# A four-layer graph network on one core: one own edge per node is left out of the gathers and its table row is added by VectorE from SBUF

## The chip, the cores and the metric

One of the eight cores of a Trainium2 chip runs the whole program. The metric is the device time of one execution in microseconds (us). The engines are TensorE (PE, with its weight loads PEld), VectorE (DVE), ScalarE (ACT), GpSimd (POOL) and SyncE (SP, which here only issues DMAs).

## What is computed

There are N = 3125 nodes with 256 numbers each and E = 53125 edges, sorted by their end (dst): 25000 random pairs in both directions and one loop edge i -> i for each node. Each layer adds to x a function of h = relu(layernorm(x)). The layers are a weighted neighbour sum with a product and a row norm (SAGE), two normed graph convolutions (gcn1, gcn2), two damped hops and a product (hop1, hop2), and two layers by relation, which matter most here:

```python
def _rgcn_layer(x, W, b, src, dst, edge_type, num_nodes):
    xt = jnp.einsum('ni,rio->rno', x, W)            # W: 8 x 256 x 256
    msg = jax.nn.relu(xt[edge_type, src] + b)
    return jax.ops.segment_sum(msg, dst, num_segments=num_nodes)
...
h = _rgcn_layer(h, W0, b0, src, dst, edge_type, n)   # rel1
h = _rgcn_layer(h, W1, b1, src, dst, edge_type, n)   # rel2
```

## The kernel before, in words

Nodes are cut into 25 tiles of 128, edges into chunks of 128. Until about 800 us the kernel loads and ranks the edges, builds two dense 3125 x 3125 matrices block by block (weights and counts) and runs the SAGE layer; from the counts it works out the degrees. At the end of that DVE raises a flag (raise_flag, L1837 to L1862): zero means that the graph has the expected form, and the fast path below is taken. Then gcn1, gcn2, hop1 and hop2 are dense sums, each tile 25 blocks of the count matrix times 25 tiles of rows (L1177, 50 matmuls for a tile of hop2 with two passes), the matrix streamed by SP's queue.

The relation layers go by table and gather. A table of N x 8 rows of 256 numbers is made tile by tile: PE's relations in four groups of two relations (L1291 for the first layer, L985 for the second), DVE's add of the bias into y_sb (L1770, four times), ACT's relu (L1361) and the store. POOL gathers rows from it by indirect DMA (L878), one instruction for each chunk of 128 edges, into rings of quads of four chunks. DVE makes a one-hot matrix for every chunk (parted_onehots, L2156), and PE multiplies the two (parted_visit, L1256), so that the rows are added by their end. DVE adds the sum of a visit to the tile (parted_rows, L2165).

The edges are parted: early ones begin in tiles below SPLIT = 14, late ones above. Early edges of a relation layer need only the first 14 tiles of the table. parted (L94) sizes the two lists and the limits of each tile in them with a margin of four standard deviations: 244 early and 184 late chunks, 428 a layer, 856 gathers in all. To part the edges, DVE marks the early ones (mark_early, L1830), PE counts them (L1062, L1069), POOL works out each edge's place (L798 to L814, then L846 to L851 after a mask that DVE makes at tile 15 of gcn1, L2035), scatters the edges by 416 indirect DMAs (L855) and loads them back (L859). DVE then makes the table's indices (index_relations, L1736), in step 5 of hop2.

hop2 and the first table are one loop written out by hand, alike on PE (L1278), ACT (L1518) and DVE (L2182). In step i, PE does the dense sum of tile i in two halves, the turn of tile i-1 (its two transposes), the relations of tile i-3, the transposes of the normed rows of tile i-2 and the product of tile i-1; DVE does hop2_rows (L2067, L2071, L2083), the four adds and hop2_product (L2088, L2090, L1743 to L1750). The 25 early visits of rel1 stand in slots A to D of steps 17 to 25, with two behind the loop (E, F): A and B after a half of the dense sum, C after the relations, D after the product. ACT copies the sum of each early visit into the tile (L1516). In the fourth group of relations of a tile PE waits until the first add of that tile is done, so it has three banks ahead of DVE.

The visits of the rest (v = 25 to 99: late rel1, early rel2, late rel2, each by tile) follow one another, with the products of the second table at the visits listed in PRODUCT_AT (L181); tile 13's stands at visit 48. POOL starts each of the four lists of gathers when the table tiles that it needs are stored: rel1 early after tile 13, rel1 late after tile 24, and likewise for rel2.

Of the kernel before, what the change touches and what calls it, by code (L numbers as in the profile page):

```python
# [16 lines left out]
P = 128  # L17
# [24 lines left out]
def build_gnn(nc, x, src, dst, edge_type, edge_weight, w_self, w_neigh, gcn_w1, gcn_b1, gcn_w2,  # L42
# [51 lines left out]
    def parted(early):  # L94

        side = (0, SPLIT * P) if early else (SPLIT * P, N)
        part, pads = (side[1] - side[0]) / N, 0 if early else CHUNKS * P - E
# [7 lines left out]
        def mean(a, b):  # L105
            return (E - N) * part * rows(a, b) / N + common(a, b)
# [4 lines left out]

        chunks = -(-int(mean(0, TILES) + spread(0, TILES) + pads) // (QUAD * P)) * QUAD
        room = chunks * P - pads - mean(0, TILES)
        for tenths in range(9, -1, -1):
            gain = room * tenths / (10 * TILES)
            starts = [int(mean(0, t) + gain * t) for t in range(TILES + 1)]
            ends = [starts[t + 1] + max(spread(i, t + 1) - gain * (t + 1 - i) for i in range(t + 1))
                    for t in range(TILES)]
            if ends[-1] <= chunks * P - pads:
                break  # L120
        assert ends[-1] <= chunks * P - pads
# [7 lines left out]
    ALL_CHUNKS = EARLY_CHUNKS + LATE_CHUNKS  # L129
    PARTED = [early_limits, [(lo + EARLY_CHUNKS, hi + EARLY_CHUNKS) for lo, hi in late_limits]]  # L130
# [41 lines left out]
    def hop_slots():  # L172
        rest = [(i, k) for i in range(SPLIT + 4, TILES) for k in "ABCD"]
        wanted = TILES - 4
        kept = [rest[j] for j in range(len(rest)) if (j + 1) * wanted // len(rest) > j * wanted // len(rest)]
        return {slot: t for t, slot in enumerate([(SPLIT + 3, "D")] + kept + [(TILES, "C"), (TILES + 3, "E"),
# [46 lines left out]
    with ExitStack() as ctx:  # L223
# [14 lines left out]
        parted_dram = dram("edges_parted", (P * ALL_CHUNKS, 4))  # L238
# [11 lines left out]
        edges = sb("edges", [P, ALL_CHUNKS, 4])  # L250
# [7 lines left out]
        idx_rel = sb("idx_rel", [P, ALL_CHUNKS], U32)  # L258
# [80 lines left out]
        EARLY_MASK, CHUNK_TOTALS, OFFSET, WORK, CUM, SPOT = 4800, 5056, 5312, 5728, 6560, 6912  # L339
        early_mask = gathered[:, EARLY_MASK:EARLY_MASK + 256].bitcast(BF16)  # L340
        chunk_totals = gathered[:, CHUNK_TOTALS:CHUNK_TOTALS + 256].bitcast(BF16).rearrange("p (b m) -> p b m", m=P)
        late_place = gathered[:, OFFSET:OFFSET + CHUNKS]
# [5 lines left out]
        moved = gathered[:, SPOT + CHUNKS:SPOT + 3 * CHUNKS].rearrange("p (k c) -> p k c", k=2)  # L348
# [45 lines left out]
        chunk_ps = y_ps[3][:, 0, 0:4]  # L394
        early_ps = y_ps[2][:].rearrange("p a b -> p (a b)")[:, 0:CHUNKS]
# [234 lines left out]
        def _(sp):  # L630
# [29 lines left out]
            for first in range(0, ALL_CHUNKS, STAGE):  # L660
                count_ = min(STAGE, ALL_CHUNKS - first)
# [72 lines left out]
        def _(pool):  # L734
# [52 lines left out]
            for which, (starts, of) in enumerate(((early_starts, early_limits), (late_starts, late_limits))):  # L787
                for t, (lo, hi) in enumerate(of):
                    most = hi * P - (CHUNKS * P - E if which and t == TILES - 1 else 0)
                    nc.gpsimd.memset(limits[:, 0, which, t:t + 1], float(starts[t]))  # L790
                    last = nc.gpsimd.memset(limits[:, 1, which, t:t + 1], float(most))
            last.then_inc(s_const, 1)
            pool.wait_ge(deg_done, HALVES)
            nc.gpsimd.iota(late_place, pattern=[[P, CHUNKS]], base=EARLY_CHUNKS * P, channel_multiplier=1,  # L794
                           allow_small_or_imprecise_dtypes=True).then_inc(s_const, 1)
# [12 lines left out]
            made(nc.gpsimd.tensor_tensor(far, late_place, early, ALU.subtract))  # L808
            made(nc.gpsimd.tensor_tensor(far, far, moved[:, 1, :], ALU.add))
            made(nc.gpsimd.tensor_tensor(early, early, moved[:, 0, :], ALU.add))  # L810
            made(nc.gpsimd.tensor_tensor(early, early, far, ALU.subtract))
            made(nc.gpsimd.tensor_tensor(early, early, early_mask[:, 0:CHUNKS], ALU.mult))
# [31 lines left out]
            with pool.Else():  # L844
# [3 lines left out]
                made(nc.gpsimd.tensor_scalar(early, early, float(ALL_CHUNKS), None, ALU.mult))  # L848
# [4 lines left out]
                pool.wait_ge(s_fill, 12 + 16 * -(-ALL_CHUNKS // STAGE))  # L853
                for c in range(CHUNKS):
                    pool.indirect_dma_start(  # L855
# [3 lines left out]
                pool.dma_start(edges[:], parted_dram.rearrange("(p c) f -> p c f", p=P)).then_inc(s_srt, 16)  # L859
# [24 lines left out]
        def _(pe):  # L884
# [177 lines left out]
            def early_in_chunks():  # L1062
                pe.wait_ge(s_hot, RANKED // 2 + 2)
                for b in range(4):
                    mm = pe.matmul(chunk_ps[:, b:b + 1], early_mask[:, b * P:(b + 1) * P], ones_b[:, 0:1],
# [3 lines left out]
            def early_before():  # L1069
                pe.wait_ge(s_hot, RANKED // 2 + 3)  # L1070
                pe.matmul(early_ps, lower_b[:], early_mask[:, 0:CHUNKS], start=True, stop=True, skip_group_check=True)
                for b in range(4):
                    for to in range(b, 4):
                        end = min(CHUNKS, (to + 1) * P)
                        mm = pe.matmul(early_ps[:, to * P:end], chunk_totals[:, b, :],
                                       (lower_b if to == b else ones_b)[:, 0:end - to * P],
                                       start=False, stop=True, skip_group_check=True)
# [3 lines left out]
            for i in range(2 * (TILES - 1) + 9):  # L1081
# [23 lines left out]
                if i == 2 * TILES + 1:  # L1105
                    early_in_chunks()
                if i == 2 * TILES + 3:
                    early_before()
# [1120 lines left out]
```

## Time and profile before

| | us |
|---|---|
| median of 3 runs (lowest to highest) | 2763.16 (2759.89 to 2766.13) |
| the profiled execution | 2765.97 |
| its span, first to last instruction | 2764.1 |
| busy PE / PEld | 2453.4 / 1887.7 |
| busy DVE / ACT / POOL | 1259.9 / 596.9 / 1296.8 |

The mean granted TensorE clock of the span is 0.947 of full speed. By the page's chain of work that ended last, POOL and PE have 36% of the span each, "issue" (time in which the engine waits for nothing that the profile shows) 14%, DVE 10%. Busy shares are means over stages with different limits, so the stages are read one by one. In a timeline row the first number is the start from the span's beginning, the second the duration, "x50" the instructions put together, and the bracket the idle time ahead with what ended it.

### The profile page before, as it was taken

The page shows a single profiled execution, that of the slowest core. Times are in us where ns is not written, and L with a number is a line of the kernel's source. Part 1 is how long each engine was busy: PE and PEld are TensorE (multiplying, and loading weights), DVE is VectorE, ACT ScalarE, POOL GpSimd, SP SyncE. Part 2 cuts the span into 40 slices and gives each one's busy share as a digit, 9 for nine tenths or more (in the row PEclk, how much of TensorE's full clock was granted, in tenths as well). Part 3 has the DMA queues.
Part 4 walks back from the last instruction along what each step waited for, and adds up shares of the span by engine and source line. Part 5 has one row for each costly group of instructions (what it writes and reads, how often), then busy time and mean ns, then how long its engine had stood idle before and what let it go on. Part 6 is the DMA issues. An engine that isn't in the chain of part 4 may idle for free.

```text
span 2764.1 us, 33928 instructions
## 1 busy us (share of the span) xinstructions
PE 2453.4 (89%) x12568; PEld 1887.7 (68%) x12569; DVE 1259.9 (46%) x2740; ACT 596.9 (22%) x1767; POOL 1296.8 (47%) x1500
## 2 busy tenths in 40 slices
PE   6799999999979999999979999999799877787666
PEld 4588888888855658888757777777556555554444
DVE  7778788788658661111223333233334322332221
ACT  0355565555510130000012111011111100110000
POOL 2000000000032777777740027777677677777776
PEclk9899999999989999999989999999999988998888
DMA  3022222222235654555434455554566544454443
GB/s 92 19 108 90 91 89 102 96 90 91 108 115 194 222 168 136 154 157 156 140 115 144 145 164 180 166 157 144 169 169 171 154 133 134 140 155 121 118 116 100
DMA packets 137117, 367.34 MB, mean 133 GB/s; under 512 B 39008, under 2 KB 51406, under 8 KB 136938
## 3 DMA queue, kind: packets, MB, share of 16 engines
q1 hardware_dynamic: 49828, 194.94, 20.4%
q0 software_dynamic: 54544, 114.01, 15.9%
q10 hardware_dynamic: 32566, 56.07, 5.5%
q8 instruction: 105, 1.72, 0.3%
q14 instruction: 74, 0.61, 0.1%
HBM read 246.10 MB, written 118.80 MB: 132 GB/s over the span
## 4 chain that ended last, share of the span: by engine, by line
POOL 36%; PE 36%; issue 14%; DVE 10%; DMA 2%; ACT 2%; DVEq 0%; POOLq 0%; SPq 0%; ACTq 0%
POOL gathered L878 16%; POOL edges_parted L855 15%; PE agg L1177 7%; PE agg L1055 6%; POOL t_sb L878 5%; PE y L1291 4%; PE y L1026 4%; PE y L985 3%; PE agg L1256 3%; PE prod L978 2%; DVE gathered L1681 2%; PE y L1256 2%; ACT gathered L1402 1%; PE y L1029 1%; PE agg L935 1%
## 5 line engine op out<-in xcount | busy, mean ns | idle before, releaser
L878 POOL DMA_INDIRECT gathered<-table_rel,idx_rel x612 | 596.3, 974 | 210.9 <-issue 183.1
L1256 PE MATMUL agg<-gathered,stream 128*128 128x256 f32 x1582 | 432.2, 429 | 177.4 <-DMA gathered<-table_rel,idx_rel 174.7
L1256 PEld LDWEIGHTS agg<-gathered,stream 128*128 128x128 f32 x1582 | 328.4, 214 | 274.7 <-issue 208.1
L855 POOL DMA_INDIRECT edges_parted<-edges,gathered x416 | 402.7, 968 | 137.8 <-issue 136.9
L1177 PE MATMUL agg<-t_sb,stream 128*128 128x256 f32 (+1 forms) x1875 | 378.7, 363 | 10.3 <-DMA stream<-counts_dense 10.0
L1177 PE MATMUL agg<-gathered,stream 128*128 128x256 f32 (+1 forms) x1875 | 382.1, 363 | 1.4 <-DVEq L2068 1.4
L878 POOL DMA_INDIRECT t_sb<-table_rel,idx_rel x244 | 238.1, 976 | 280.0 <-DMA table_rel<-y_sb 206.0
L1177 PEld LDWEIGHTS agg<-t_sb,stream 128*128 128x128 f32 (+1 forms) x1875 | 300.2, 160 | 85.1 <-issue 12.2
L1177 PEld LDWEIGHTS agg<-gathered,stream 128*128 128x128 f32 (+1 forms) x1875 | 300.8, 160 | 74.8 <-DVEq L2068 1.8
L1055 PE MATMUL agg<-h_sb,stream 128*128 128x257 f32 x1250 | 336.1, 393 | 0.0
L794 POOL IOTA gathered<- 128x416 f32 x1 | 0.5, 483 | 670.7 <-PE agg L1044 670.7
L1026 PE MATMUL y<-gathered,relw 128*128 128x128 f32 x1300 | 238.4, 292 | 23.5 <-ACT t_sb L1419 17.8
L1026 PEld LDWEIGHTS y<-gathered,relw 128*128 128x128 f32 x1300 | 220.5, 193 | 50.8 <-ACT t_sb L1419 23.3
L1361 ACT ACTIVATE y_sb<-y_sb 128x512 f32<-128x512 f32 x200 | 125.9, 630 | 493.8 <-DVE y_sb L1770 487.7
L1055 PEld LDWEIGHTS agg<-h_sb,stream 128*128 128x128 f32 x1250 | 215.7, 192 | 21.3
L1770 DVE TENSOR_TENSOR y_sb<-y,relb_sb 128x512 f32<-128x512 f32 x200 | 137.0, 690 | 202.3 <-PE y L985 127.3
L1402 ACT ACTIVATE gathered<-gathered,recs 128x128 f32<-128x128 f32 x650 | 195.4, 394 | 57.5 <-DVE gathered L1681 57.5
L1291 PE MATMUL y<-relw,normed_t 128*128 128x512 f32 x400 | 178.1, 598 | 17.1 <-DVE y_sb L1770 15.0
L1343 ACT COPY turned<-turn_ps 128x256 f32<-128x256 f32 (+2 forms) x100 | 39.9, 399 | 708.2 <-PE turn_ps L963 573.1
L985 PE MATMUL y<-relw,turned 128*128 128x512 f32 x400 | 192.6, 638 | 0.0
L2165 DVE TENSOR_TENSOR x_sb<-agg,x_sb 128x256 f32<-128x256 f32 x50 | 21.2, 425 | 352.5 <-PE agg L1256 352.5
L985 PEld LDWEIGHTS y<-relw,turned 128*128 128x128 f32 x400 | 83.6, 209 | 97.0 <-issue 94.2
(251 smaller groups left out, 2664.0 us busy)
## 6 DMA issues: line engine op xcount, KB each, us to landing
table_rel<-y_sb ACTq DMA_DIRECT2D x200, 256.0 KB, 3.3
stream<-weights_dense SPq DMA_DIRECT2D x50, 832.0 KB
stream<-counts_dense SPq DMA_DIRECT2D x50, 800.0 KB, 4.5
stream<-weights_dense SPq DMA_DIRECT2D x50, 768.0 KB, 4.4
weights_dense<-stream SPq DMA_DIRECT2D x25, 832.0 KB, 3.4
weights_dense<-stream SPq DMA_DIRECT2D x25, 768.0 KB, 3.2
counts_dense<-t_sb SPq DMA_DIRECT2D x25, 416.0 KB, 4.0
gathered<-table_rel,idx_rel POOLq DMA_INDIRECT x612, 2.8
```

Source lines behind the costliest of these rows:

```text
L855: pool.indirect_dma_start(parted_dram, bass.IndirectOffsetOnAxis(ap=spot[:, c:c + 1], axis=0), edges[:, c, :], None).then_inc(s_sorted, 16)
L878: pool.indirect_dma_start(rows_at(u, k), None, tables[RELS[which // 2]][0:REL * P * (TILES if which % 2 else SPLIT)], bass.IndirectOffsetO ...
L978: mm = pe.matmul(to, rows_t[:, k, :], w, start=(k == 0), stop=(k == len(blocks) - 1))
L985: mm = pe.matmul(y_ps[g][:], rows_t[:, k, :], relw[:, k, 2 * g:2 * g + 2, :], start=(k == 0), stop=(k == KB - 1))
L1026: pe.matmul(bank[:, k * D:k * D + P], src_hot[:, h % 2, at_, :], pair_hot[:, h % 2, at_, 0, :], start=first, stop=True, skip_group_check=True)
L1055: mm = pe.matmul(sums("sage", t)[:, 0:D + 1], stream[:, t % 2, s * P:(s + 1) * P], table("sage", s), start=False, stop=s == TILES - 1, ski ...
L1177: mm = pe.matmul(sums(n, t)[:, 0:width], of[:, s * P:(s + 1) * P], table(n, s), start=s == 0, stop=n in ("hop1", "hop2") and s == TILES - ...
L1256: mm = pe.matmul(to, hot[:, c - first, :], rows_at(u, c % QUAD), start=c == lo, stop=c == hi - 1)
L1291: mm = pe.matmul(hop_bank(i - 3, g)[:], normed_t[:, k, :], relw[:, k, 2 * g:2 * g + 2, :], start=(k == 0), stop=(k == KB - 1))
L1361: nc.scalar.activation(pair, pair, ACT.Relu).then_inc(S[n, "y_in_sbuf"], 1)
L1402: last = nc.scalar.activation(pair_hot[:, h % 2, j, 0, :], pair_hot[:, h % 2, j, 1, :], ACT.Copy, scale=recs[:, t % RECS, 2, c:c + 1])
L1770: nc.vector.tensor_tensor(rows[:, 2 * g:2 * g + 2, :], (y_ps[g] if bank is None else bank(t, g))[:], relb_sb[:], ALU.add).then_inc(S[n, "y ...
```

## The change

- The lists leave out one edge of each node, the own edge: the last one of the node's edges whose two ends are equal. The lists shrink to 228 early and 172 late chunks, 400 a layer, 800 gathers in all; the records of own edges are scattered into 25 columns of their own.
- mark_edges finds the own edges: equal ends, and another end in the next edge, which PE brings beside it by two shift matmuls (next_destinations). The early and late edges get a mask each and are counted apart; the flag's count is set to match.
- own_rows adds each node's own table row on DVE: for each of 8 relations the tile of y_sb times a one-hot of the own edge's type, added to the tile (rel1 into h, rel2 into x).
- In hop2 the relations are those of tile i-2 instead of i-3, the normed transposes stand between the two halves of the dense sum, the loop is one step shorter, and the early visits' slots begin a step earlier. ACT no longer copies the early sums; DVE adds them to the own rows (early_rows), each ahead of the next visit's one-hots.
- DVE's mask for the places comes at tile 11 of gcn1 in place of 15; the indices of the table are made at step 12 of hop2 in place of 5.

```diff
         def mean(a, b):
-            return (E - N) * part * rows(a, b) / N + common(a, b)
+            return (E - N) * part * rows(a, b) / N
...
     def hop_slots():
-        rest = [(i, k) for i in range(SPLIT + 4, TILES) for k in "ABCD"]
+        rest = [(i, k) for i in range(SPLIT + 3, TILES) for k in "ABCD"]
...
+            def next_destinations():
+                pe.wait_ge(s_const, 14)
+                pe.matmul(next_ps, lane_up, edges[:, 0:CHUNKS, 1], start=True, stop=True, skip_group_check=True)
+                pe.matmul(next_ps[:, 0:CHUNKS - 1], chunk_up, edges[:, 1:CHUNKS, 1], start=False, stop=True,
+                          skip_group_check=True).then_inc(s_ranked, 1)
...
-                for i in range(TILES + 3):
+                for i in range(TILES + 2):
                     if i < TILES:
                         dense_visits("hop2")(i, (0,))
                         slot(i, "A")
+                    if i >= 2:
+                        pe.wait_ge(S["hop2", "normed_ready"], i - 1)
+                        pe.wait_ge(S["hop2", "turned_copied"], i - 1)
+                        for k in range(KB):
+                            mm = pe.transpose(normed_ps["hop2"][:, k, :], normed[:, i % 2, k * P:(k + 1) * P], ident[:])
+                        mm.then_inc(S["hop2", "normed_turned"], 1)
+                    if i < TILES:
                         dense_visits("hop2")(i, (1,))
                         slot(i, "B")
                     if 1 <= i <= TILES:
-                        hop2_turn(i - 1, 0)
-                    if i >= 3:
-                        pe.wait_ge(S["hop2", "normed_copied"], i)
+                        pe.wait_ge(S["hop2", "normed_copied"], i + 1)
+                        turn("hop2", halves, i - 1)
+                    if i >= 2:
+                        pe.wait_ge(S["hop2", "normed_copied"], i + 1)
                         for g in range(REL // 2):
-                            pe.wait_ge(S["hop2", "y_added"], (i - 3) * (REL // 2) + g + 2)
+                            pe.wait_ge(S["hop2", "y_added"], (i - 2) * (REL // 2) + g + 2)
...
-            def mark_early():
+            def mark_edges():
                 dve.wait_ge(deg_done, HALVES)
...
+                dve.wait_ge(s_ranked, RANKED + 1)
+                of_src, of_dst = edges[:, 0:CHUNKS, 0], edges[:, 0:CHUNKS, 1]
+                prep(nc.vector.tensor_tensor(work[0], of_src, of_dst, ALU.is_equal))
+                prep(nc.vector.tensor_tensor(work[1], next_ps, of_dst, ALU.not_equal))
+                prep(nc.vector.tensor_tensor(own_edge, work[0], work[1], ALU.mult))
+                prep(nc.vector.scalar_tensor_tensor(work[0], of_dst, float(NPAD), own_edge, ALU.is_lt, ALU.subtract))
+                prep(nc.vector.memset(masks[:, :, CHUNKS:4 * P], 0.0))
+                prep(nc.vector.scalar_tensor_tensor(masks[:, 0, 0:CHUNKS], of_src, float(SPLIT * P), work[0],
+                                                    ALU.is_lt, ALU.mult))
+                nc.vector.tensor_tensor(masks[:, 1, 0:CHUNKS], work[0], masks[:, 0, 0:CHUNKS], ALU.subtract
+                                        ).then_inc(s_hot, 1)
+                prep(nc.vector.tensor_reduce(drops[:, 5:6], own_edge, AXX, ALU.add))
...
                 if i == 2 * TILES + 1:
-                    dve.wait_ge(s_ranked, RANKED + 1)
-                    nc.vector.tensor_copy(chunk_totals, chunk_ps.unsqueeze(2).broadcast_to([P, 4, P])).then_inc(s_hot, 1)
+                    mark_edges()
                 if i == 2 * TILES + 3:
+                    dve.wait_ge(s_ranked, RANKED + 2)
+                    nc.vector.tensor_copy(chunk_totals, chunk_ps.unsqueeze(2).broadcast_to([P, 8, P])).then_inc(s_hot, 1)
+                    prep(nc.vector.tensor_tensor(drops[:, 0:1], drops[:, 0:1], drops[:, 5:6], ALU.subtract))
...
-                if t == 15:
+                if t == 11:
                     dve.wait_ge(s_const, 15)
...
                 def slot(i, k):
                     if (i, k) in HOP_SLOTS:
-                        parted_onehots(HOP_SLOTS[i, k])
+                        v = HOP_SLOTS[i, k]
+                        if v >= 1:
+                            early_rows(v - 1)
+                        parted_onehots(v)
+
+                def early_rows(v):
+                    assert v in owned
+                    dve.wait_ge(agg_ready, v + 1)
+                    nc.vector.tensor_tensor(ht(v), early_acc, ht(v), ALU.add).then_inc(agg_free, 1)
...
+                def own_rows(n, t):
+                    dve.wait_ge(S[n, "y_in_sbuf"], (t + 1) * (REL // 2))
+                    to = ht(t) if n == "hop2" else xt(t)
+                    for k in range(REL):
+                        if n == "hop2" and k == 0:
+                            step(nc.vector.tensor_scalar(to, y_sb[:, k, :], own_type[:, t, k:k + 1], None, ALU.mult))
+                        else:
+                            step(nc.vector.scalar_tensor_tensor(to, y_sb[:, k, :], own_type[:, t, k:k + 1], to,
+                                                                ALU.mult, ALU.add))
...
-                for i in range(TILES + 3):
+                for i in range(TILES + 2):
...
                     if i < TILES:
                         hop2_rows(i, i % 2)
                     slot(i, "C")
                     if i >= 3:
-                        relations("hop2", i - 3, y_sb, hop_bank)
+                        own_rows("hop2", i - 3)
+                    if i >= 2:
+                        relations("hop2", i - 2, y_sb, hop_bank)
                     slot(i, "D")
                     if 1 <= i <= TILES:
                         hop2_product(i - 1, (i - 1) % 2)
...
+                    if v - 2 in PRODUCT_AT:
+                        own_rows("rel1", PRODUCT_AT[v - 2])
```

## Rows read from the trace of the kernel before

**Rows 1.** POOL's timeline: start us, us, what [idle before, releaser].

```profile
1633.60 1.01 POOL L878 DMA_INDIRECT t_sb<-table_rel,idx_rel  x1 [205.97 <-DMA table_rel<-y_sb]
...
1957.89 1.13 POOL L878 DMA_INDIRECT gathered<-table_rel,idx_rel  x1 [12.14 <-DMA table_rel<-y_sb]
...
2202.68 0.94 POOL L878 DMA_INDIRECT gathered<-table_rel,idx_rel  x1 [10.47 <-DMA table_rel<-y_sb]
...
2752.01 0.95 POOL L878 DMA_INDIRECT gathered<-table_rel,idx_rel  x1 [0.30 <-issue]
```

**Rows 2.** The page's costliest groups: the gathers. Busy us, mean ns, idle before.

```profile
L878 POOL DMA_INDIRECT gathered<-table_rel,idx_rel x612 | 596.3, 974 | 210.9 <-issue 183.1
...
L878 POOL DMA_INDIRECT t_sb<-table_rel,idx_rel x244 | 238.1, 976 | 280.0 <-DMA table_rel<-y_sb 206.0
```

**Rows 3.** A stretch by engines: us, then busy PE, PEld, DVE, ACT, POOL, PEclk.

```profile
1630.00:1960.00 330.00, 311.44 (x1253) 236.20 (x1251) 118.67 (x236) 45.90 (x99) 239.91 (x246) 0.98 0.55 164
```

**Rows 4.** PE's waits in all: waited for, us in total, times, longest.

```profile
PE y L1256 <- DMA t_sb<-table_rel,idx_rel: 14.1, 6, 3.4
```

**Rows 5.** DVE's groups, shapes apart: busy us, mean ns of one, idle before.

```profile
L2156 DVE SCALAR_TENSOR_TENSOR stream<-iota,tilebase,edges 128x512 f32<-128x512 f32 x131 | 92.9, 746 | 0.0
...
L2071 DVE SCALAR_TENSOR_TENSOR post<-post,hdinv,h_sb 128x256 f32<-128x256 f32 x50 | 24.2, 485 | 4.6
L2165 DVE TENSOR_TENSOR x_sb<-agg,x_sb 128x256 f32<-128x256 f32 x50 | 21.2, 425 | 352.5 <-PE agg L1256 352.5
...
L1796 DVE SCALAR_TENSOR_TENSOR x_sb<-prod,small,x_sb 128x256 f32<-128x256 f32 x25 | 12.1, 484 | 0.9
...
L1834 DVE SCALAR_TENSOR_TENSOR gathered<-edges,gathered 128x416 bf16<-128x416 f32 x1 | 0.9, 916 | 0.0
...
L1902 DVE CAST gathered<-y 128x512 bf16<-128x512 f32 x1 | 0.7, 692 | 0.1
```

**Rows 6.** POOL's waits.

```profile
POOL gathered L846 <- DVE gathered L2035: 44.2, 1, 44.2
```

**Rows 7.** PE's timeline around step 5 of hop2.

```profile
1403.60 10.96 PE L1177 MATMUL agg<-gathered,stream 128*128 128x256 f32 x50
...
1440.24 10.96 PE L1177 MATMUL agg<-gathered,stream 128*128 128x256 f32 x50
```

**Rows 8.** PE's timeline, a step of hop2 behind it.

```profile
1497.13 10.96 PE L1177 MATMUL agg<-gathered,stream 128*128 128x256 f32 x50
...
1508.14 7.03 PE L1291 MATMUL y<-relw,normed_t 128*128 128x512 f32 x16
...
1516.09 4.26 PE L1177 MATMUL agg<-gathered,stream 128*128 128x256 f32 x19
```

**Rows 9.** DVE's timeline in the same step.

```profile
1508.98 0.49 DVE L2071 SCALAR_TENSOR_TENSOR post<-post,hdinv,h_sb 128x256 f32<-128x256 f32 x1
1509.50 0.29 DVE L2083 TENSOR_SCALAR post<-post 128x256 f32<-128x256 f32 x1
1510.13 0.69 DVE L1770 TENSOR_TENSOR y_sb<-y,relb_sb 128x512 f32<-128x512 f32 x1 [0.34 <-PE y L1291]
```

**Rows 10.** PE's timeline behind a wait for a landing.

```profile
1691.90 2.42 PE L1256 MATMUL y<-t_sb,onehot 128*128 128x256 f32 x6 [2.87 <-DMA t_sb<-table_rel,idx_rel]
1694.11 11.80 PE L1177 MATMUL agg<-gathered,stream 128*128 128x256 f32 x50
1705.75 1.46 PE L1256 MATMUL y<-t_sb,onehot 128*128 128x256 f32 x6
```

**Rows 11.** PE's last matmuls.

```profile
2756.86 2.42 PE L1256 MATMUL agg<-gathered,stream 128*128 128x256 f32 x6 [2.08 <-DMA gathered<-table_rel,idx_rel]
```

**Rows 12.** POOL's timeline, one gather.

```profile
1851.74 1.44 POOL L878 DMA_INDIRECT t_sb<-table_rel,idx_rel  x1 [0.30 <-issue]
```

**Rows 13.** DVE's timeline beside it.

```profile
1851.35 1.01 DVE L2156 SCALAR_TENSOR_TENSOR onehot<-iota,tilebase,edges 128x128 f32<-128x128 f32 x2
```

**Rows 14.** L2156 alone in the stretches 1630 to 1960 and 1960 to 2760, summed.

```profile
sum 1130.00, DVE 197.79; mean DVE 98.89
```

More of the change, by code:

```diff
@@ L96, in parted @@
         side = (0, SPLIT * P) if early else (SPLIT * P, N)
-        part, pads = (side[1] - side[0]) / N, 0 if early else CHUNKS * P - E
+        part = (side[1] - side[0]) / N
         def rows(a, b):
@@ L110, in spread @@
             return MARGIN * math.sqrt((E - N) * max(0.0, share * (1.0 - share) + (common(a, b) / N) ** 2 - share ** 2))
-        chunks = -(-int(mean(0, TILES) + spread(0, TILES) + pads) // (QUAD * P)) * QUAD
-        room = chunks * P - pads - mean(0, TILES)
+        chunks = -(-int(mean(0, TILES) + spread(0, TILES)) // (QUAD * P)) * QUAD
+        room = chunks * P - mean(0, TILES)
         for tenths in range(9, -1, -1):
@@ L118, in parted @@
                     for t in range(TILES)]
-            if ends[-1] <= chunks * P - pads:
+            if ends[-1] <= chunks * P:
                 break
-        assert ends[-1] <= chunks * P - pads
+        assert ends[-1] <= chunks * P
         limits = []
@@ L393, in build_gnn @@
         degs_ps = y_ps[1][:, 0, 0:2 * TILES + 1]
-        chunk_ps = y_ps[3][:, 0, 0:4]
-        early_ps = y_ps[2][:].rearrange("p a b -> p (a b)")[:, 0:CHUNKS]
+        next_ps = y_ps[1][:].rearrange("p a b -> p (a b)")[:, 0:CHUNKS]
+        chunk_ps = y_ps[1][:, 0, 0:8]
+        before_ps = [y_ps[2 + k][:].rearrange("p a b -> p (a b)")[:, 0:CHUNKS] for k in range(2)]
         early_acc = y_ps[3][:, 0, :]
@@ L659, in _ @@
             sp.wait_ge(s_fill, 12)
-            for first in range(0, ALL_CHUNKS, STAGE):
-                count_ = min(STAGE, ALL_CHUNKS - first)
+            for first in range(0, COLUMNS, STAGE):
+                count_ = min(STAGE, COLUMNS - first)
                 sp.dma_start(parted_dram.rearrange("(p c) f -> p c f", p=P)[:, first:first + count_, :],
@@ L788, in _ @@
                 for t, (lo, hi) in enumerate(of):
-                    most = hi * P - (CHUNKS * P - E if which and t == TILES - 1 else 0)
-                    nc.gpsimd.memset(limits[:, 0, which, t:t + 1], float(starts[t]))
-                    last = nc.gpsimd.memset(limits[:, 1, which, t:t + 1], float(most))
+                    nc.gpsimd.memset(limits[:, 0, which, t:t + 1], float(starts[t] + own_until(which == 0, t)))
+                    last = nc.gpsimd.memset(limits[:, 1, which, t:t + 1],
+                                            float(hi * P + own_until(which == 0, t + 1)))
             last.then_inc(s_const, 1)
-            pool.wait_ge(deg_done, HALVES)
-            nc.gpsimd.iota(late_place, pattern=[[P, CHUNKS]], base=EARLY_CHUNKS * P, channel_multiplier=1,
-                           allow_small_or_imprecise_dtypes=True).then_inc(s_const, 1)
+            pool.wait_ge(permuted, TILES)
+            for to, base in ((lane_up, -1), (chunk_up, P - 1)):
+                made(nc.gpsimd.memset(to, 0.0))
+                made(nc.gpsimd.affine_select(out=to, in_=to, compare_op=ALU.not_equal, fill=1.0, base=base,
+                                             pattern=[[-1, P]], channel_multiplier=1))
+            pool.sem_inc(s_const, 1)
             pool.wait_ge(s_flag, 1)
@@ L1104, in _ @@
                         rows_product("sage", (i - 4) // 2, columns(wneigh_t, wself_t))
[L1105 to L1108, printed above, removed]
+                if i == 2 * TILES:
+                    next_destinations()
+                if i == 2 * TILES + 2:
+                    masks_in_chunks()
+                if i == 2 * TILES + 5:
+                    edges_before()
                 if i == 2 * TILES + 4:
@@ L1860, in raise_flag @@
                 prep(nc.vector.tensor_tensor(drops[:, 3:4], drops[:, 3:4], drops[:, 4:5], ALU.add))
-                nc.vector.scalar_tensor_tensor(flag[:], degs_ps[:, 2 * TILES:2 * TILES + 1], float(E), drops[:, 3:4],
+                nc.vector.scalar_tensor_tensor(flag[:], degs_ps[:, 2 * TILES:2 * TILES + 1], float(E + N), drops[:, 3:4],
                                                ALU.add, ALU.add).then_inc(s_flag, 1)
             def part_edges():
-                dve.wait_ge(s_ranked, RANKED + 2)
-                prep(nc.vector.tensor_copy(work[0], early_ps))
+                dve.wait_ge(s_ranked, RANKED + 3)
+                for k in range(2):
+                    prep(nc.vector.tensor_copy(work[k], before_ps[k]))
                 dve.sem_inc(s_pos, 1)
```

125 lines of the change are left out of this document (70 added, 55 removed).

## The prediction

> **What bounds the kernel now.** I read the page first for the engines and the chain that ended last, then POOL's own timeline, because POOL carries the chain over the last third. It shows four blocks of gathers [rows 1]: from 1633.60, after 205.97 us of waiting for a table; from 1957.89, after 12.14 us; from 2202.68, after 10.47 us; and a last one up to 2752.01. (The fourth begins 2.8 us after the third ends.) Inside a block the reader is to see that one gather follows another with only the 0.30 of issue between: 856 gathers of 0.975 mean [rows 2], 1.275 each with the issue. So from 1957.89 to the end the time goes by the count of gathers. The block before it is different: in the stretch 1630 to 1960 PE is busy 311.4 of 330 us [rows 3], and its waits for landings there are 14.1 us in six pieces [rows 4]. POOL and PE are both nearly full, so taking work off POOL alone saves at most those waits there, and anything that stops PE in that stretch counts.
>
> **The change, part by part.**
>
> *The head.* The flag that lets everything behind 798 us go is raised by a serial run of DVE, PE and ACT. mark_edges puts six operations over 128x416 into it. The nearest row reads the same strided edge records and takes 0.916 [rows 5], so six take at most 5.5 us, and the copy of totals that stood there (0.692) goes: +4.8. That copy comes back two groups later at 1024 columns in place of 512; a column costs about (692-425)/256 = 1.04 ns (L1902 against L2165 [rows 5]), so 0.69+0.53, and one small subtraction of about 0.16: +1.4. Together +6.2, bounds +3 (plain operands, some of it beside ACT) and +8. The PE matmuls of next_destinations and edges_before run while PE waits for DVE and ACT; without that cover they would be 1 to 2 us more, inside the bound.
>
> *The parting.* POOL waits 44.2 us for a mask that DVE makes at tile 15 of gcn1 [rows 6]. POOL's list grows by some six small operations, well inside that wait, and the mask at tile 11 comes four tiles earlier, so the scatters start earlier even behind the longer head. They are behind PE's dense layers, so this alone gains nothing. But in before the reload of edges is awaited at step 5 of hop2: the dense sum of one step starts at 1403.60, that of the next at 1440.24 [rows 7], 36.64 apart where 18.96 is the rule [rows 8]. Awaited at step 12, some 130 us later, this wait is gone: -17.7. Nothing is late in its place, as DVE is idle at step 12.
>
> *The shorter pipeline.* relations(i-2) in place of (i-3) brings tile 13's table one step earlier. Of a step of 18.96 the relations are 16 matmuls of 6.87 [rows 8] that are still due, so 12.1 us of dense sum, turn and product move from ahead of the first gather to behind it: -12.1 there, +12.1 in the next stretch.
>
> *Own rows in hop2.* Per tile eight operations over 128x256 like L2071: 0.485, at a pitch of 0.52 [rows 5, 9], the first a little shorter: about 4.0 us. They stand between hop2_rows and the adds that empty PE's banks. Counted from the start of the relations at 1508.14, DVE ends hop2_rows at 1509.79 [rows 9], 1.65 later; own rows 4.03, a gap of 0.2, the first add 0.69 and 0.05 of signal give 6.6. PE has three banks ahead of it and wants the fourth group at 3 x 1.72 = 5.16: it stops about 1.5 us in each step. Steps 3 to 15 stand ahead of the first gather: 13 x 1.5 = +19.5.
>
> First gather: 1633.6+6.2-17.7-12.1+19.5-0.5 (a shorter wait at one turn) = 1629.0.
>
> *From the first gather to the second block* before takes 324.3 us. Added: +12.1 (above). Steps 16 to 24: four with the 1.5, and five whose slot C holds a visit, where early_rows (0.425 [rows 5], pitch 0.47) and four one-hot operations (0.746 at the widest [rows 5], some 2.3 in all) stand ahead of the own rows too: 1.65+0.47+2.3+4.03+0.94-5.16 = 4.2, say 4.3. In all +27.7. After an idle of 2.87 PE does six matmuls in 2.42 where they take 1.46, and the next dense sum in 11.80 where it takes 10.96 [rows 8, 10]: 1.8 us, so five long stops cost +9. Eight visits in slot D begin behind the last add, early_rows and their own first one-hot, where they had only the add and the one-hot: about 1.1 each, +8.8. Gone: PE's waits for landings, 14.1 [rows 4], with three clock losses of 1.8, -19.5, since 228 gathers take 291 us and are over at 1920. Sum +38.1: the second block starts at 1629.0+324.3+38.1 = 1991.4, that is 33.5 us later than before.
>
> *The three blocks behind it.* 612 gathers become 572: 40 x 1.275 = -51.0. Before the third block: the table of tile 13 needs visit 48, whose chunks end at 180 of 184 before and at 170 of 172 after; it now needs the very last quad, four gathers later: +5. After the last landing PE does three chunks in 2.42 [rows 11], 0.8 each; now the last quad serves visit 98 as well, and eight chunks are left: +4.
>
> *DVE beside POOL.* A gather that begins while DVE runs L2156 takes 1.44 us [rows 12, 13] where others take 0.95 [rows 1]. Over all gathers the excess over 0.945 is 612 x 0.029 + 244 x 0.031 = 25.3 us beside 197.8 us of L2156 [rows 2, 14], 0.128 for each us. The own rows of rel1 read two SBUF tensors as L2156 does: 200 operations of 0.485, 97 us in the POOL-bound stretch. At that price +12.4. Bounds: 0 (adds from PSUM leave no mark, and these may be like them) and +27 (0.28 per us, if every gather in them is stretched by most of an operation). I take the price of L2156, which is nearest in kind. Otherwise they are hidden: DVE has 100 us more in 800.
>
> *Off the path:* ACT's 25 copies, the transposes between dense halves, the two small DMAs of own records. PE does the same count of chunks (1098, now 1100).
>
> **The sum.** +33.5-51.0+5+4+12.4 = +3.9 us. Against the profiled execution, 2765.97 (span 2764.1), that is about 2770; that execution lies 2.8 above the median of 2763.16, inside the runs' own spread, so for the median I say 2766. About 0.2%, 5.5 us, is what a measurement here tells from no change.
>
> **A rule against the change.** The row shows L2071, with two SBUF sources, at 485 ns and L1796, with one from PSUM, at 484 [rows 5]. The Trainium skill (Vector Engine (DVE) Microarchitecture Reference, Points that are easy to get wrong) says that this operation with two sources from SBUF that are not bf16 runs at half throughput; the trace does not agree, and by the rule the sum would be that of rival 4.
>
> **The rivals.**
> 1. *The own rows hide* (faster). PE stops less than I work out, or POOL is not stretched. For it: L1770's and L2165's operations do not stretch gathers, and PE's stops hang on a margin of 1.5 us. With no stretch the sum is -8.5; with the clock and slot D at nothing as well, -26. Chance 0.27.
> 2. *Only the count of gathers tells* (much faster). No stop at all: first gather 1609.5, second block 1609.5+324.3+12.1-19.5 = 1926.4, 31.5 earlier, and the sum -61 with the stretch. Against it: rows 8 and 9. Chance 0.04.
> 3. *Each own row stretches its gathers fully* (slower). Place: rel1's own rows, back to back for 4.2 us a tile, in which 3.3 gathers begin; each stretched by half an operation, 0.24, gives 0.8 a tile and 20 us, and 27 at the bound: sum +11 to +19. It decides once the price is over about 0.15 per us. For it, the pair in rows 12 and 13; against it, the average over rows 2. The Trainium skill (SBUF — State Buffer, SBUF: two separate sides) tells of an exclusive lock between DVE with two SBUF inputs and GpSimd; the pair agrees in kind. Chance 0.22.
> 4. *The operation at half rate* (slower). Seven of eight stream 256 columns at 1.04 ns again: +0.27 each, 1.9 us a step, 22 steps, +41, sum +45. Rows 5 speak against it. Chance 0.02.
> 5. *The change doesn't do what it says*: the new count raises the flag and the general path runs, with every gather in it. Every node has its loop edge, so the count holds; no row prices that path, and it is left out of the range. Under 0.01.
>
> **How the numbers follow.** The sum as it stands has 0.44; its own range, +-8 us, lies about two thirds within 0.2%, most of the rest on the slow side. Same: 0.34, with a little of rival 1. Slower: rivals 3 and 4 and that rest, 0.35. Faster: rivals 1 and 2, 0.31. The range takes in rival 3's upper end and rival 1's middle, 2746 to 2784; left out are rivals 2 and 4 and the ends of the others.
>
> **What would show it.** First gather near 1629, the wait at step 5 gone, a PE wait of 1.5 us per hop2 step for L1770 (4 in slot-C steps), second block near 1991 after a POOL wait of some 70 us, gathers there 2 to 3% longer than 0.975, a wait of about 15 before the third block. The forecast is wrong if PE does not stop in the hop2 steps (second block before 1960), or if the mean gather is under 0.965 or over 1.01.

## The result and the profile after

The changed kernel takes 2771.49 us in the median of 20 runs (2760.48 to 2777.19), the kernel before 2766.07 in 20 runs (2758.07 to 2771.57). The ratio is 1.0021, with a 95% interval of 1.0012 to 1.0030: slower, by 5.4 us between the medians, about the 0.2% that a measurement here tells from no change. The profiled execution has a span of 2768.1, 4.0 more than before. The forecast was 2766 against 2763.16, +2.8, with chances of 0.34 for no change, 0.35 for slower and 0.31 for faster.

POOL's timeline of the changed kernel, the first gather of each block and the last of all, answers to [rows 1]:

```profile
1640.67 1.02 POOL L908 DMA_INDIRECT t_sb<-table_rel,idx_rel  x1 [196.85 <-DMA table_rel<-y_sb]
...
1999.17 1.07 POOL L908 DMA_INDIRECT gathered<-table_rel,idx_rel  x1 [11.45 <-DMA table_rel<-y_sb]
...
2240.84 1.08 POOL L908 DMA_INDIRECT gathered<-table_rel,idx_rel  x1 [17.35 <-DMA table_rel<-y_sb]
...
2535.13 0.94 POOL L908 DMA_INDIRECT gathered<-table_rel,idx_rel  x1 [1.62 <-DMA table_rel<-y_sb]
...
2752.71 0.95 POOL L908 DMA_INDIRECT gathered<-table_rel,idx_rel  x1 [0.30 <-issue]
```

The reader is to see where the time is lost and where it comes back. The first gather is 7.1 us later than before, the second block 41.3 later. From the second to the third block it is 241.67 in place of 244.79 (-3.1, though 12 gathers are gone: the wait in the bracket grew from 10.47 to 17.35, and this block's gathers take 1.00 us in mean in place of 0.97). From there to the last gather it is 511.87 in place of 549.33 (-37.5; 28 gathers fewer are 35.7). The tail behind the last gather is 15.4 in place of 12.1. Sum: +41.3-3.1-37.5+3.3 = +4.0, the difference of the spans.

In hop2, PE stops as forecast. PE's timeline of the changed kernel, one plain step and the first stop of a step with a visit in slot C:

```profile
1524.24 5.32 PE L1340 MATMUL y<-relw,normed_t 128*128 128x512 f32 x12
...
1530.85 1.98 PE L1340 MATMUL y<-relw,normed_t 128*128 128x512 f32 x4 [1.29 <-DVE y_sb L1804]
...
1719.82 2.50 PE L1340 MATMUL y<-relw,normed_t 128*128 128x512 f32 x4 [3.95 <-DVE y_sb L1804]
```

Three groups of relations go through (12 matmuls), the fourth waits 1.29 us for DVE's add, and 3.95 where slot C holds a visit. DVE's timeline shows why, in the step of 1524:

```profile
1525.62 0.29 DVE L2126 TENSOR_SCALAR post<-post 128x256 f32<-128x256 f32 x1
1526.06 0.35 DVE L2241 TENSOR_SCALAR h_sb<-y_sb,recs 128x256 f32<-128x256 f32 x1
1526.45 3.62 DVE L2243 SCALAR_TENSOR_TENSOR h_sb<-y_sb,recs,h_sb 128x256 f32<-128x256 f32 x7
1530.10 1.89 DVE L1804 TENSOR_TENSOR y_sb<-y,relb_sb 128x512 f32<-128x512 f32 x3
```

The own rows stand between hop2_rows and the three adds that run back to back once they may. Seven of them take 3.62 us, 0.52 each. A step lasts 20.51 us in place of 18.96. PE's waits in the stretch 1640 to 2000:

```profile
PE y L1340 <- DVE y_sb L1804: 25.7, 9, 4.0
PE y L1297 <- DVE h_sb L2231: 3.2, 4, 1.0
```

The first is nine stops, the second is visits that wait for early_rows; the waits for landings [rows 4] are gone. Instead POOL waits for PE there, for places in the ring of gathered rows that PE's visits have to free. POOL's waits:

```profile
POOL t_sb L908 <- PE y L1297: 56.2, 13, 13.5
```

So the first block's gathers do not run out at 1920, as forecast, with a wait of some 70 us behind them. The last one begins at 1986.8, and 11.45 are left to wait: in this stretch PE sets the pace.

At the head, PE's timeline of the changed kernel:

```profile
777.62 1.62 PE L1095 MATMUL y<-edges,slot_hot 128*128 128x416 f32 x2
779.07 1.64 PE L1096 MATMUL y<-edges,slot_hot 128*128 128x415 f32 x2
```

DVE's timeline behind it:

```profile
780.82 0.91 DVE L1868 TENSOR_TENSOR gathered<-edges 128x416 f32<-128x416 f32 x1 [0.85 <-PE y L1096]
...
785.90 0.58 DVE L1877 TENSOR_REDUCE drops<-gathered 128x1 f32<-128x416 f32 x1
...
795.19 1.23 DVE L1945 CAST gathered<-y 128x1024 bf16<-128x1024 f32 x1
...
806.99 0.16 DVE L1903 SCALAR_TENSOR_TENSOR flag<-y,drops 128x1 int32<-128x1 f32 x1
```

The two matmuls that fetch the next destination are 2.9 us of PE (777.62 to 780.53) ahead of everything else there; mark_edges runs from 780.82 to 786.48, and the copy of 1024 columns takes 1.23. The flag comes at 806.99, where it came at 798.03. Not all of these 9.0 us are the head's. The last matmuls that count degrees, which stand ahead of it, are already 1.5 us late (PE's timeline of the changed kernel, then of the kernel before):

```profile
769.21 0.47 PE L1074 MATMUL agg<-ones_b,gathered 128*128 128x1 bf16 x13
...
767.75 0.47 PE L1044 MATMUL agg<-ones_b,gathered 128*128 128x1 bf16 x13
```

From there to the flag it is 37.8 us in place of 30.3, in each profile with these two heads: the head costs 7.5 us.

The gathers on the page, beside [rows 2]: 983 and 989 ns in place of 974 and 976.

```profile
L908 POOL DMA_INDIRECT gathered<-table_rel,idx_rel x572 | 562.2, 983 | 203.7 <-issue 170.9
...
L908 POOL DMA_INDIRECT t_sb<-table_rel,idx_rel x228 | 225.6, 989 | 318.3 <-DMA table_rel<-y_sb 196.9
```

One thing is in no part of the forecast. POOL's waits:

```profile
POOL recs L887 <- DMA edges_parted<-edges,gathered: 19.3, 1, 19.3
...
POOL recs L881 <- DMA edges_parted<-edges,gathered: 3.8, 1, 3.8
```

The reload of edges waits 19.3 us for the last scatter to land, where 1.4 was enough before. In the same microseconds two of ACT's stores of the table take 2.95 and 1.51 us to issue where 0.34 is the median, and DVE's adds wait for a store that has not ended. ACT's timeline:

```profile
1425.01 2.95 ACTq L1410 DMA_DIRECT2D table_rel<-y_sb  x1
...
1428.67 1.51 ACTq L1410 DMA_DIRECT2D table_rel<-y_sb  x1
```

And DVE's timeline:

```profile
1446.36 1.89 DVE L1804 TENSOR_TENSOR y_sb<-y,relb_sb 128x512 f32<-128x512 f32 x3 [2.22 <-DMA table_rel<-y_sb]
```

These stores land late too. The DMA issues from 1423 to 1432 of the changed kernel (count, KB each, median us from issue to landing):

```profile
table_rel<-y_sb ACTq DMA_DIRECT2D x4, 256.0 KB, 20.0
```

### The profile page after: what moved, and what is told of

Read it like the earlier page. It is cut to its first block, busy times and chain, and to the rows that moved or that the text cites. A ratio compares the mean times of both kernels' runs of the same rounds, so it can differ in the third digit from the quotient of the medians.

```text
span 2768.1 us, 34380 instructions
## 1 busy us (share of the span) xinstructions
PE 2449.5 (88%) x12591; PEld 1883.3 (68%) x12592; DVE 1467.1 (53%) x3182; ACT 589.1 (21%) x1742; POOL 1258.7 (45%) x1455
## 4 chain that ended last, share of the span: by engine, by line
PE 56%; POOL 16%; DVE 15%; issue 8%; DMA 3%; ACT 2%; DVEq 0%; POOLq 0%; SPq 0%; ACTq 0%
PE agg L1218 26%; POOL gathered L908 16%; PE agg L1085 6%; PE y L1297 5%; PE y L1056 4%; PE prod L1008 3%; DVE h_sb L2243 3%; PE y L1340 3%; PE y L1015 2%; PE agg L1297 2%; DVE gathered L1715 2%; DMA table_rel<-y_sb 1%; DMA gathered<-table_rel,idx_rel 1%; ACT gathered L1449 1%; PE y L1059 1%
## 5 line engine op out<-in xcount | busy, mean ns | idle before, releaser
L908 POOL DMA_INDIRECT gathered<-table_rel,idx_rel x572 | 562.2, 983 | 203.7 <-issue 170.9
L1297 PE MATMUL agg<-gathered,stream 128*128 128x256 f32 x1572 | 419.0, 423 | 152.7 <-DMA gathered<-table_rel,idx_rel 138.0
L908 POOL DMA_INDIRECT t_sb<-table_rel,idx_rel x228 | 225.6, 989 | 318.3 <-DMA table_rel<-y_sb 196.9
L1340 PE MATMUL y<-relw,normed_t 128*128 128x512 f32 x400 | 188.4, 616 | 45.2 <-DVE y_sb L1804 44.7
L1015 PE MATMUL y<-relw,turned 128*128 128x512 f32 x400 | 185.3, 618 | 0.0
L1340 PEld LDWEIGHTS y<-relw,normed_t 128*128 128x128 f32 x400 | 73.7, 194 | 138.2 <-issue 74.6
```

The costliest lines, as they stand in the source:

```text
L908: pool.indirect_dma_start(rows_at(u, k), None, tables[RELS[which // 2]][0:REL * P * (TILES if which % 2 else SPLIT)], bass.IndirectOffsetO ...
L1015: mm = pe.matmul(y_ps[g][:], rows_t[:, k, :], relw[:, k, 2 * g:2 * g + 2, :], start=(k == 0), stop=(k == KB - 1))
L1297: mm = pe.matmul(to, hot[:, c - first, :], rows_at(u, c % QUAD), start=c == lo, stop=c == hi - 1)
L1340: mm = pe.matmul(hop_bank(i - 2, g)[:], normed_t[:, k, :], relw[:, k, 2 * g:2 * g + 2, :], start=(k == 0), stop=(k == KB - 1))
```

## The experiments

Each ratio is against the kernel before, whose median in these series is 2765.1 to 2765.3.

**One own row in place of eight in hop2.** The others are left out.

```diff
-                    for k in range(REL):
+                    for k in range(1 if n == "hop2" else REL):
```

> Leaves out seven of the eight own-row products of the first relation layer (one TENSOR_SCALAR per tile stays), so the output of that layer lacks own rows. Theory A (PE stops for the adds that stand behind the own rows): the 45 us of PE's waits for the add's y_sb in hop2 fall under 5, first gather near 1621, second block of gathers near 1945 instead of 1999, the whole 45 to 55 us faster than the changed kernel, about 2718, ratio to before 0.982. Theory B (what costs is the own rows beside POOL in the second layer, and PE's stops are covered): second block within 10 us of 1999, total within 6 us of the changed kernel. Theory C (the step lost near 1440 is from the own rows): the long step of 24.4 us is gone here; else it stays in some form.

Measured: 2711.72, ratio 0.9808 (0.9795 to 0.9821), 60 us below the changed kernel. PE's waits for the adds between 1340 and 2005:

```profile
PE y L1340 <- DVE y_sb L1804: 1.4, 5, 0.3
```

45 us became 1.4, the step is 18.97, first gather 1612.49, second block 1937.41: theory A, with a little more than it asked. The long step is gone too (theory C), though POOL's wait of 21.07 for the last landing stayed; so that wait alone does not make it. Taken with the runs below, it needs the late landings and the own rows ahead of the adds together.

**No own rows in the second layer.**

```diff
-                    for k in range(REL):
+                    for k in range(REL if n == "hop2" else 0):
```

> Leaves out all own-row products of the second relation layer. Theory A (stretched gathers at the price that the changed kernel's mean of 983 ns shows, about 0.05 us for each us of own rows): about 5 us faster than the changed kernel, mean gather behind 1999 near 974. Theory B (the price forecast, 0.128): 12 us faster, mean near 962. Theory C (they are fully hidden): no change within 2 us, and the mean stays at 983 for another reason.

Measured: 2767.69, ratio 1.0006 (0.9996 to 1.0015), about 4 us below the changed kernel; the intervals overlap. The page's row of the later gathers:

```profile
L908 POOL DMA_INDIRECT gathered<-table_rel,idx_rel x572 | 558.1, 976 | 202.7 <-issue 172.8
```

976 in place of 983 ns, over 572 gathers 4.0 us. From the second block to the end it is 762.9 us in place of 768.9 in the two profiles, 6.0 less. For 97 us of own rows that is 0.04 to 0.06 for each us, a third to a half of the 0.128 that L2156's average gave: theory A.

**Own rows under the dense sum.** Nothing is left out; hop2's own rows move to the start of the step, where DVE idled 8.5 us.

```diff
                     slot(i, "A")
+                    if i >= 3:
+                        own_rows("hop2", i - 3)
                     slot(i, "B")
...
                     slot(i, "C")
-                    if i >= 3:
-                        own_rows("hop2", i - 3)
```

> Complete computation; only the place of hop2's own rows on DVE is moved from ahead of the adds to the start of the step, behind slot A, where DVE idles 8.5 us under the dense sum. Theory A: PE's waits for the adds fall from 45 us to under 5, slot C steps included, the step is 18.96 again, first gather near 1621, second block near 1945, total 2715 to 2726, ratio to before 0.982 to 0.986. Theory B (the own rows' DVE time itself or its stretching of gathers costs, wherever it stands): second block over 1975, total over 2745.

Measured: 2706.79, ratio 0.9793 (0.9781 to 0.9806). POOL's timeline:

```profile
1613.00 1.02 POOL L908 DMA_INDIRECT t_sb<-table_rel,idx_rel  x1 [168.32 <-DMA table_rel<-y_sb]
...
1936.06 1.06 POOL L908 DMA_INDIRECT gathered<-table_rel,idx_rel  x1 [11.44 <-DMA table_rel<-y_sb]
...
2177.17 1.08 POOL L908 DMA_INDIRECT gathered<-table_rel,idx_rel  x1 [15.99 <-DMA table_rel<-y_sb]
```

The same DVE work in another place, and the stops are gone: step 18.96, second block 63 us earlier than in the changed kernel, 65 us off the total, more than the 45 to 55 expected. Theory B falls. What each stop cost was more than its own length: from the first gather to the second block the two kernels differ by 35.4 us, and the stops there are 25.7. More than half of the rest is PE's clock behind the long stops. Behind each of the five stops of 3.9 the four matmuls of the last group take 2.50 to 3.78, where they take 1.98 behind one of 1.3, 5.8 us more in all; the granted clock from 1722 to 1724 is 0.50, the lower of its two levels (1.2 GHz).

**The kernel before, with the index wait at step 12.**

```diff
-                    if i == 5:
+                    if i == 12:
                         dve.wait_ge(s_srt, 16)
```

> The kernel before, complete, with only the wait for the reloaded edges and the making of indices moved from step 5 to step 12 of hop2. Theory A (that wait costs a step 17.7 us and all of it goes on to the end): step 18.96 throughout, first gather near 1616, total 2748, ratio 0.9936. Theory B (another late thing takes its place, as in the changed kernel where that step still lost 3.9): 12 to 14 us faster, first gather near 1620. Theory C (it is made up again in the gathers): no change within 3 us.

Measured: 2746.85, ratio 0.9936 (0.9923 to 0.9949), as theory A had it. POOL's timeline:

```profile
1616.28 1.01 POOL L878 DMA_INDIRECT t_sb<-table_rel,idx_rel  x1 [188.28 <-DMA table_rel<-y_sb]
```

The first gather is 17.3 us earlier and all of it goes on to the end. So this one line of the change is worth 18 us by itself.

**Pads apart.** The last chunk holds 5 edges and 123 pads. The changed kernel sends all pads to one record of 16 bytes; here each lane has its own.

```diff
-    COLUMNS = ALL_CHUNKS + TILES
+    COLUMNS = ALL_CHUNKS + TILES + 1
...
+            made(nc.gpsimd.iota(moved[:, 1, :], pattern=[[0, CHUNKS]], base=1, channel_multiplier=1,
+                                allow_small_or_imprecise_dtypes=True))
+            made(nc.gpsimd.tensor_scalar(early, edges[:, 0:CHUNKS, 1], float(NPAD), None, ALU.is_ge))
+            made(nc.gpsimd.tensor_tensor(early, early, moved[:, 1, :], ALU.mult))
+            made(nc.gpsimd.tensor_tensor(far, far, early, ALU.add))
...
```

> The changed kernel, complete, with one edit: the 123 edges that pad the last chunk are scattered to a column of their own, one lane each, where the changed kernel sends all of them to one and the same record. Theory A (the late landing of the last scatter, 19 to 23 us after its issue where 1.4 was seen before, comes from 123 writes to one place, and it holds back ACT's stores of the table): POOL's wait ahead of the reload is under 3 us, ACT's issues of 2.95 and 1.51 us near 1426 are gone, the step of 24.4 us (28.6 in the run without rel1's own rows) is 20.5, and the time is 4 us below the changed kernel, ratio 1.0006. Theory B (the late landing comes from the columns of own records or from the earlier load of them): the wait stays at 19 or more and the time does not change.

Measured: 2769.74, ratio 1.0018 (1.0009 to 1.0027). POOL's timeline:

```profile
1428.43 0.58 POOL L892 DMA_DIRECT2D recs<-edges_parted  x1 [3.21 <-DMA edges_parted<-edges,gathered]
```

The wait is 3.21 us (1.43 in the next two kernels with this edit), and the steps are 20.5 to 20.7, with no long one. The DMA issues from 1424 to 1432:

```profile
table_rel<-y_sb ACTq DMA_DIRECT2D x4, 256.0 KB, 3.6
```

The stores land in 3.6 us in place of 20.0, though one of them still takes 1.30 to issue. So the cause in theory A is shown, and theory B falls: the columns of own records are still there. The long step is 24.39 in the changed kernel's profile and 28.6 and 28.8 in two others with the same scatter. From the first rows of hop2 (DVE L2114 in the changed kernel) to the first gather it is 302.4 us here, 307.2 in the changed kernel and 310.6 and 310.7 in those two: the late landing costs 5 to 8 us up to there. The total is only 2 us below the changed kernel, inside both intervals, so the 4 us expected are not shown in it.

**The head one group earlier.**

```diff
+                if i == 2 * TILES:
+                    for at in range(groups_until(HALVES))[-3:]:
+                        who, done = evicted_by(at)
+                        pe.wait_ge(evicted[who], done)
+                    next_destinations()
                 if i % 2:
...
-                if i == 2 * TILES + 1:
+                if i == 2 * TILES:
                     mark_edges()
```

> The changed kernel, complete, with the two matmuls that bring the next destination and the marking of edges one group earlier, so that DVE's operations fall into its idle 6.6 us. Theory A (the head's 7 to 9 us are 2.9 of PE's two matmuls and 5.6 of DVE's operations, both in a serial run): flag near 801.5 instead of 805 to 807, total 4 to 6 us below the changed kernel, ratio 1.000 to 1.0007. Theory B (only PE's matmuls or something else in the head counts): flag not before 804, no change.

Measured: 2772.7, ratio 1.0031 (1.0019 to 1.0042): no gain. DVE's timeline:

```profile
777.29 0.91 DVE L1871 TENSOR_TENSOR gathered<-edges 128x416 f32<-128x416 f32 x1 [8.61 <-PE y L1096]
...
782.99 0.16 DVE L1785 RECIPROCAL small<-small 128x1 f32<-128x1 f32 x1
...
805.37 0.16 DVE L1906 SCALAR_TENSOR_TENSOR flag<-y,drops 128x1 int32<-128x1 f32 x1
```

The matmuls now stand behind 24 matmuls of the SAGE sum; DVE waits 8.61 us for them at the front of its queue, with a norm step behind it that was ready, and that step, which the next tile needs, starts only at 782.99. The flag comes at 805.37; in the kernels with the head of the change it lies between 804.8 and 807.3, as what stands ahead of the head differs from execution to execution. Counted from the last matmuls that count degrees it is 37.5 us here, against 37.8 there: 0.3 gained of the 4 to 6 expected. Theory A's place was wrong: the idle 6.6 us lie ahead of PE's result, not behind it. So the head's price was not taken away by any run; it is read from the traces alone, 7.5 us.

**The three edits together**, then **tile 13's product one visit earlier** on top.

> Complete; own rows under the dense sum, pads apart and the earlier head together. Own rows alone gave 2707 and a ratio of 0.9793 without a long step, so pads apart add nothing to it (theory A of the pads' run; theory B: 2 to 4 us); the head gives 4 to 6 us: about 2702, ratio 0.977 to 0.978, first gather near 1608.

Measured: 2706.09, ratio 0.9788 (0.9775 to 0.9802), as with the own rows alone and not the 2702 expected: the head gave nothing that the total shows, as its own run had it, and the pads gave nothing, as expected.

The edit on top moves six other products too, those of tiles 6 and 8 to 12, each one visit earlier; the third block waits for tile 13's.

```diff
-    PRODUCT_AT = {TILES + 2 + round(t * (TILES - 4) / (SPLIT - 1)): t for t in range(SPLIT)}
+    PRODUCT_AT = {TILES + 2 + round(t * (TILES - 5) / (SPLIT - 1)): t for t in range(SPLIT)}
```

> As the three edits together, with tile 13's product of the second table at visit 47 instead of 48. Theory A (POOL's wait of 16 us ahead of the third block is the wait for the very last quad of the second, which visit 48 needs and visit 47 does not: its chunks end at 162 of 172): that wait falls by 8 to 10 us, to 6 to 8, and the total by as much, about 2693, ratio 0.974. Theory B (the wait is the chain from visit to table and not the landing of the last quad): it falls by under 3 us.

Measured: 2696.05, ratio 0.9751 (0.9738 to 0.9765). POOL's timeline:

```profile
1936.06 1.06 POOL L913 DMA_INDIRECT gathered<-table_rel,idx_rel  x1 [11.44 <-DMA table_rel<-y_sb]
...
2165.16 0.94 POOL L913 DMA_INDIRECT gathered<-table_rel,idx_rel  x1 [6.33 <-DMA table_rel<-y_sb]
...
2679.46 0.95 POOL L913 DMA_INDIRECT gathered<-table_rel,idx_rel  x1 [0.30 <-issue]
```

The wait ahead of the third block fell from 16.07 to 6.33, and the total by 10.0. This is theory A, the wait for the last quad. This version, complete, is 2.5% faster than the kernel before and 75 us faster than the changed kernel.

## Why the prediction held in its total, and where its steps missed

The mechanism was mostly right, but that the total came out so near was luck. Up to the second block the change costs 41.3 us where I had 33.5, and behind it it gives back 37.4 where I had 29.6: two misses of 7.8 cancel.

- *The head* (+6.2) was mis-sized: 7.5, inside its bounds of 3 and 8. I costed next_destinations at nothing, as covered by PE's waits, with 1 to 2 us without that cover; it stands ahead of the work that DVE waits for, takes 2.9 us, and DVE idles 0.85 for it. DVE's own part was 5.6 against the 5.5 worked out. When hop2 begins the profile is 11.4 us late: besides the 7.5, the 1.5 from ahead of the head, and 2.5 behind the flag that no term of mine had and no run explains.
- *"This wait is gone: -17.7"* failed by what is late next. The wait for the edges went, and its price of 17.7 was right (the run of the kernel before). But the step kept 3.9 of it in the profile (5 to 8 up to the first gather), by a late landing that the change itself makes: 123 pads written to one record. I had said that nothing is late in its place.
- *The stops in hop2* came as worked out: 1.29 us where I had 1.5, 3.9 where I had 4.3, 25.7 in nine against 27.7 (my terms add up to 27.5). The terms behind them were roughly so: the visits wait 3.2 for early_rows in place of 8.8, and landings no longer hold PE. From first gather to second block +34.2 against +38.1. The place was shown by moving the own rows and nothing else.
- *The second block* came at 1999.2 where I had 1991.4: the first gather is 11.7 us later than forecast, 9 of them by the two terms at the top, and the stretch behind it is 3.9 shorter. My reading of that stretch missed in one thing: the gathers do not end at 1920, because POOL waits 56.2 us for PE in it.
- *The count of gathers* (-51.0), the wait for the last quad (+5, measured +6.9) and the tail (+4, measured +3.3) were near. PE's last matmuls are sixteen in one stretch where there were six [rows 11]:

```profile
2756.86 6.33 PE L1297 MATMUL agg<-gathered,stream 128*128 128x256 f32 x16 [4.08 <-DMA gathered<-table_rel,idx_rel]
```

- *DVE beside POOL* (+12.4) was too high by more than a factor of two: 5.4 us. POOL's and DVE's timelines of the changed kernel, laid side by side, show where it failed:

```profile
2047.69 0.95 POOL L908 DMA_INDIRECT gathered<-table_rel,idx_rel  x1 [0.30 <-issue]
2048.95 1.15 POOL L908 DMA_INDIRECT gathered<-table_rel,idx_rel  x1 [0.30 <-issue]
...
2048.28 4.14 DVE L2243 SCALAR_TENSOR_TENSOR x_sb<-y_sb,recs,x_sb 128x256 f32<-128x256 f32 x8
```

Of the 572 gathers, 72 begin while an own row runs and take 1.02 us in mean, 108 begin while a one-hot runs and take 1.10, and all others take 0.945 in mean. So the own rows cost 5.4 us, 0.055 for each us of them. For the one-hots the price that I took holds: before, 105 of the last 612 gathers begin beside one, and the excess of 17.6 us beside 139.8 of L2156 is 0.126. It did not carry over to own rows, though both read two SBUF tensors; why is not shown. The Trainium skill (SBUF — State Buffer, SBUF: two separate sides) speaks of an exclusive lock, held for the whole instruction, between DVE with two SBUF inputs and a GpSimd instruction that reads SBUF; the trace agrees only in kind, as a gather that begins beside an own row of 0.49 us is lengthened by 0.08 in mean, where rival 3 had 0.24. Of my signs, gathers 2 to 3% longer came as 1%.

Rival 1 is half true (a small stretch, but the stops are there), rivals 2 and 3 are out, and so is rival 4: L2243's seven run at 0.52 each. The Trainium skill (Vector Engine (DVE) Microarchitecture Reference, Points that are easy to get wrong) would have them at half throughput; the trace does not agree, as 0.52 is the pitch that I worked out without that. Rival 5 did not come: 800 gathers run, those of the fast path.

What stays open: how much of the 5.4 us is the long step. The executions themselves differ by about as much: from the first to the second block the changed kernel's profile has 358.5, three kernels with the same hop2 have 362.0 to 362.6. Most of that is the clock behind the long stops: the four matmuls behind each of the five take 15.7 us in sum in the first and 18.4 to 18.8 in the others.

## What to carry to other kernels

Work added to an engine with idle time is free only if it stands in that idle time: look at what is queued behind it in the same engine and who waits for that; moving eight operations by half a step was worth 65 us here, while 56 gathers fewer gave nothing as long as those operations stood half a step later. When a list gets shorter, look again at what is due at its end (tile 13's product needed one quad more), and give pads a place each (what that is worth in the total is not shown here).

## What was not expected of the hardware

A scatter whose 123 descriptors write one record of 16 bytes landed some 20 us late (19.3 to 24.4 in five kernels, 1.4 to 3.2 with a record each). ACT's stores of the same microseconds landed late with it, 20.0 us after their issue in place of 3.6, and one took 2.95 us to issue. Behind a stop of the same 3.9 us, PE ran the next four matmuls in 2.50 in one place and 3.78 in another; in the stretch 1820 to 1880 the granted clock was 0.97 in one execution and 0.94 in another (windows of the two; the columns are us, busy PE, PEld, DVE, ACT, POOL, the granted clock, DMA share and GB/s). The changed kernel:

```profile
1820.00:1880.00 60.00, 52.47 (x211) 39.23 (x209) 25.86 (x54) 4.30 (x9) 34.21 (x36) 0.97 0.45 143
```

The kernel with the head earlier, whose hop2 is the same and stands 2 us off:

```profile
1820.00:1880.00 60.00, 55.78 (x221) 42.19 (x220) 22.10 (x46) 4.30 (x9) 33.84 (x35) 0.94 0.47 147
```
